# Last chunk of an attention and feed-forward kernel: two projection halves, one normalisation and matmuls without a reader

## The chip, the cores and the metric

The kernel runs on the 8 cores of one Trainium2 chip. Cores 0 to 3 are on one die, 4 to 7 on the other. Each core computes two of the sixteen sequences and none talks to another. Each has a TensorE (PE, matmuls), a VectorE (DVE), a ScalarE (ACT), a GpSimd (POOL) and a SyncE (SP), which here only starts DMAs. The metric is the device time of the slowest core in microseconds (us).

## What is computed

One pre-norm transformer block over x of shape 16 x 2048 x 1024. The attention mask is a Fenwick mask: query i sees a few near keys and the keys that lie a power of two behind it.

```
def reference(x, W_qkv, b_qkv, W_proj, b_proj, Win, bin_, W1, b1, W2, b2, Wout, bout):
    q, k, v = split_heads(layernorm(x) @ W_qkv + b_qkv)          # 16 heads of 64
    attn = softmax(where(fenwick_mask, q @ k.T * 64**-0.5, -inf))
    x = x + (attn @ v) @ W_proj + b_proj
    s = layernorm(x) @ Win + bin_                                # 1024 -> 64
    h = relu(s[..., None] * W1 + b1)                             # 64 x 16
    g = einsum('btmh,mh->btm', h, W2) + b2
    return x + g @ Wout + bout                                   # 64 -> 1024
```

## The kernel before

**Tiling.** A core's 2 x 2048 tokens are 16 chunks of 256, and each chunk is two tiles of 128 tokens. Chunks are numbered c, tiles t = 2c + i. In the last chunk the code calls z = 15 the chunk and t = 31 the last tile, so t - 1 is the other tile of that chunk and t - 2 and t - 3 are the tiles of the chunk before. Each engine has its own instruction stream, written out by hand, and goes through it strictly in that order; semaphores tie the streams together.

**One tile's way.** For every tile, `scores` (16 query-key blocks in 8 steps s), `exp_p` on ScalarE, `mask_p` on VectorE and `pv` on TensorE build the near part of the attention in the PSUM tile p_o. `far_add` (L1020) adds the far keys, one to three sets of scaled values that GpSimd made (`far_values`), by identity matmuls into the same p_o. `o_norm` on VectorE divides by the sum (a reciprocal at L481, a multiplication into s_obuf at L485). s_obuf is transposed, `proj` (L1029) multiplies it by W_proj in two halves g = 0 and 1 of 512 columns, and `resid1` on VectorE adds each half to x (L494), collects statistics (L497) and, after half 1, aggregates them (L500). `ln2_rstd` on ScalarE (L668, L671) makes the reciprocal deviation, and `ln2_norm` on VectorE (L507) writes the normalised tile into s_xn.

**The feed-forward part of a chunk.** `w_in` (L1047) multiplies the two transposed tiles by Win. `s_copy` on ScalarE (L735) takes the result out, `hidden` (L767) makes eight blocks of hidden units one after the other, `w_2` (L1055) sums them, `g_copy` (L774) takes the result out, and `w_out` multiplies by Wout; `resid2` on VectorE (L513) adds each of the four halves to x, and SP stores the tile.

**The last chunk.** It has a stream of its own on every engine. The output of tile t - 1 is transposed by a DMA into s_tmp. That of the last tile is transposed by TensorE: `last_transposes(0, ...)` (L1210) into the two score banks, from which ScalarE and VectorE each copy a half (`last_copy(0)`, L853 and L595) into s_tmp; `last_proj` (L1241) is its projection. The feed-forward part of chunk z - 1 runs in between: `w_in(z - 1)`, `s_copy`, `hidden` x8, `w_2(z - 1)`, `g_copy`, then three output halves into p_o (L1307) and the fourth at L1101. That of chunk z goes tile by tile: `w_in_tile` (L1217), `s_tile` (L858), `hidden_tile` and `hidden_half`, `w_2_tile` (L1224), `g_tile` (L870), `w_out_half` (L1230). The transposed s_xn that `w_in` reads comes by DMA from SP (`x2_t`, L294), except for the last tile, which `last_transposes(1, ...)` brings by way of TensorE.

ScalarE's stream at the end is: the last exp, `ln2_rstd(t-2)`, `last_copy(0)`, `s_copy(z-1)`, `hidden` 0 and 1, `ln2_rstd(t-1)`, `hidden` 2 to 7, `ln2_rstd(t)`, `g_copy(z-1)`, `s_tile(z,0)`, `last_copy(1)` and the tile-wise rest.

**Banks.** Three PSUM banks p_job serve all jobs in turn. The list `pool_jobs` fixes their order: job number n goes to bank n mod 3, and `take` makes TensorE wait until job n - 3 has been copied out. Jobs are named by kind (PJ a projection half, WI, W2 and WO the feed-forward matmuls), chunk and part.

Of the kernel before, what the change touches and what calls it, by code (L numbers as in the profile page):

```python
# [63 lines left out]
def pool_jobs():  # L64

    jobs = [("X1", 0, 0), ("X1", 0, 1)] + [("Q", 0, j) for j in range(3)]
    jobs += [("X1", 1, 0), ("X1", 1, 1), ("Q", 0, 3)] + [("Q", 1, j) for j in range(4)] + [("K", 0, j) for j in range(4)]
    jobs += [("K", 1, 0), ("K", 1, 1), ("V", 0, 0), ("V", 0, 1), ("K", 1, 2), ("K", 1, 3), ("V", 0, 2), ("V", 0, 3)]
    jobs += [("V", 1, 0), ("V", 1, 1), ("V", 1, 2), ("BP", 0, 0), ("BP", 0, 1), ("PJ", 0, 0), ("PJ", 0, 1), ("V", 1, 3)]
    for n in range(1, NIDX - 1):  # L70
        a, b, z = n + 1, n - 1, n - 2
        order = [("Q", a, 0), ("WO", z, 0), ("WO", z, 1), ("Q", a, 1), ("Q", a, 2), ("WO", z, 2), ("Q", a, 3),
                 ("WO", z, 3), ("K", a, 0), ("PJ", b, 2), ("PJ", b, 3), ("K", a, 1), ("K", a, 2), ("K", a, 3),
                 ("V", a, 0), ("WI", b, 0), ("V", a, 1), ("V", a, 2), ("PJ", n, 0),
                 ("PJ", n, 1), ("W2", b, 0), ("V", a, 3)]
        late = [("V", NIDX - 1, 2), ("V", NIDX - 1, 3)]
        jobs += [j for j in order if 0 <= j[1] < NIDX and j not in late]
    z = NIDX - 1
    jobs += [("WO", z - 2, 0), ("WO", z - 2, 1), ("V", z, 2), ("WO", z - 2, 2), ("V", z, 3), ("WO", z - 2, 3)]
    jobs += [("PJ", z - 1, 2), ("PJ", z - 1, 3), ("PJ", z, 0), ("PJ", z, 1), ("WI", z - 1, 0), ("PJ", z, 2), ("PJ", z, 3)]  # L80
    jobs += [("W2", z - 1, 0), ("WI", z, 0), ("WO", z - 1, 3), ("WI", z, 1), ("W2", z, 0), ("WO", z, 0), ("WO", z, 1)]
    jobs += [("W2", z, 1), ("WO", z, 2), ("WO", z, 3)]
    return jobs
# [6 lines left out]
def build_program():  # L90
# [29 lines left out]
    with st:  # L120
        wqkv = sbt("s_wqkv", NDC * 3 * C, BF16)
        wproj = sbt("s_wproj", NDC * C, BF16)
# [305 lines left out]
        def _(dve):  # L428
# [42 lines left out]
            def mask_p(s):  # L471
                w = 512 if qg_of(s // 8) else 256
                p0 = (s % 4) * 512
                dve.wait_ge(m_exp, s + 1)
                dve.tensor_tensor(pm[:, p0:p0 + w], pm[:, p0:p0 + w], mask[:, 0:w], OP.min).then_inc(m_mask)  # L475
# [26 lines left out]
            def ln2_norm(t):  # L502
                c, i = t // TPC, t % TPC
                dve.wait_ge(m_rs2, t + 1)
                if c:
                    dve.wait_ge(m_x2t[i], 16 * c)
                dve.tensor_scalar(xn2[:, i * C:(i + 1) * C], x_tile(c, i), mv2[:, 2 * i:2 * i + 1],  # L507
                                  rs2[:, i:i + 1], OP.subtract, OP.mult).then_inc(m_n2)
# [124 lines left out]
            resid1(t - 2, 1)  # L633
            for s in (14, 15):
                mask_p(S + s)
            ln2_norm(t - 2)
            resid1(t - 1, 0)
            o_norm(t)
            last_copy(0, view(tmp, VA_W + 512, (128, 4), (1, 128)))
            resid1(t - 1, 1)  # L640
            resid1(t, 0)
# [259 lines left out]
        def _(pe):  # L901
# [140 lines left out]
            def w_in(c):  # L1042
# [5 lines left out]
                                  start=(d == 0), stop=(d == NDC - 1))  # L1048
                m.then_inc(m_wi)

            def w_2(c):
                b = take("W2", c, 0)
                for ic in range(8):
                    pe.wait_ge(m_h, 8 * c + ic + 1)
                    m = pe.matmul(b[:, 0:CH], w2exp[:, ic * 128:(ic + 1) * 128], hid[:, ic * CH:(ic + 1) * CH],  # L1055
                                  start=(ic == 0), stop=(ic == 7))
                m.then_inc(m_w2)

            def w_in_tokens(c):
# [146 lines left out]
            def last_transposes(k, src, o):  # L1206

                for h in range(2):
                    for d in range(4):
                        t = pe.transpose(psc[h][:, :].bitcast(BF16)[:, d * 128:(d + 1) * 128],  # L1210
                                         src[:, o + (4 * h + d) * 128:o + (4 * h + d + 1) * 128], ident[:, :])
                    t.then_inc(m_ltr)
# [77 lines left out]
            for s in range(8, 12):  # L1290
                pv(S + s)
                scores(S + s + 4)
            proj(t - 1, 0, tmp)
            for s in range(12, 16):
                pv(S + s)
            far_add(t)
            proj(t - 1, 1, tmp)
            pe.wait_ge(m_exp, 8 * NTL)
            pe.wait_ge(m_on, t + 1)
            last_transposes(0, obuf, 0)  # L1300
            w_in(z - 1)
            last_proj(0)
            last_proj(1)
            w_2(z - 1)
            for j in range(3):
                pe.wait_ge(m_w2e, z)
                pe.matmul(po[:, j * 512:(j + 1) * 512], gaug[:, (j // 2) * 128:(j // 2 + 1) * 128],  # L1307
                          wout[:, (j % 2) * 512:(j % 2 + 1) * 512], start=True, stop=True).then_inc(m_wo)
# [8 lines left out]
            pe.wait_ge(m_ltd, 2)  # L1317
            w_in_tile(z, 1)
            w_2_tile(z, 0)
            pe.wait_ge(m_w2e, z + 1)  # L1320
            w_out_half(z, 0)
            w_out_half(z, 1)
            w_2_tile(z, 1)
            pe.wait_ge(m_w2e, z + 2)
            w_out_half(z, 2)
            w_out_half(z, 3)
# [49 lines left out]
```

## Time and profile before

| | us |
|---|---|
| median of 3 runs | 677.35 |
| lowest and highest | 676.7 and 678.18 |
| profiled execution, span of the slowest core (6) | 673.8 |
| spans of the other seven cores | 670.8 to 673.1 |
| TensorE busy on core 6 | 635.6 |
| VectorE, ScalarE, GpSimd busy on core 6 | 486.7, 379.3, 344.0 |

The span runs from a core's first instruction to its last. For the profiled execution the page gives the span alone; the median of the runs lies 3.55 us above it, and the running time outside the span is taken to be that. Times in the rows are counted from the start of a core's own span. A row of the timeline gives the start, the duration of the whole group to the end of its last member, the engine, the line, the operation, what is written and what is read, shapes, the count, and in brackets the idle time ahead of it and what ended that. Matmuls are pipelined, so that the last one's drain is part of a group's duration and a next group can start before it. Line numbers in the rows are those of the kernel before.

### The profile page before, as it was taken

The page shows a single profiled execution, that of the slowest core. Times are in us where ns is not written, and L with a number is a line of the kernel's source. Part 1 is how long each engine was busy: PE and PEld are TensorE (multiplying, and loading weights), DVE is VectorE, ACT ScalarE, POOL GpSimd, SP SyncE. Part 2 cuts the span into 40 slices and gives each one's busy share as a digit, 9 for nine tenths or more (in the row PEclk, how much of TensorE's full clock was granted, in tenths as well). Part 3 has the DMA queues.
Part 4 walks back from the last instruction along what each step waited for, and adds up shares of the span by engine and source line. Part 5 has one row for each costly group of instructions (what it writes and reads, how often), then busy time and mean ns, then how long its engine had stood idle before and what let it go on. Part 6 is the DMA issues. An engine that isn't in the chain of part 4 may idle for free.

```text
span 673.8 us, 18495 instructions; the slowest of 8 cores (670.8 to 673.8 us)
## 1 busy us (share of the span) xinstructions
PE 635.6 (94%) x5978; PEld 445.1 (66%) x5978; DVE 486.7 (72%) x816; ACT 379.3 (56%) x897; POOL 344.0 (51%) x469
## 2 busy tenths in 40 slices
PE   1999699999999999999999999999999999999895
PEld 1685276676767777676767667676767767676453
DVE  4314558787786978889686767677687978886876
ACT  2254255747475665647565575757565574746544
POOL 4000344355276685869764041427356585989500
PEclk9999899999999999999999999999999999999996
DMA  8999922544444353354545446354544444433323
GB/s 183 169 166 202 161 48 49 97 125 80 157 81 144 91 96 121 71 156 80 141 95 95 142 97 140 70 152 95 158 80 116 106 60 147 96 95 48 87 57 141
DMA packets 142188, 75.74 MB, mean 112 GB/s; under 512 B 129359, under 2 KB 129487, under 8 KB 142096
## 3 DMA queue, kind: packets, MB, share of 16 engines
q1 hardware_dynamic: 136368, 65.58, 41.1%
q0 software_dynamic: 5728, 8.98, 8.9%
q8 instruction: 52, 0.85, 0.5%
q14 instruction: 40, 0.33, 0.2%
HBM read 35.29 MB, written 16.78 MB: 77 GB/s over the span
## 4 chain that ended last, share of the span: by engine, by line
PE 73%; DMA 10%; DVE 6%; issue 4%; another core or an unknown queue 3%; ACT 3%; SPq 1%; POOL 1%; DVEq 0%; ACTq 0%; POOLq 0%
PE p_job L936 27%; PE p_job L1029 13%; PE p_job L952 12%; DMA s_wqkv<-wqkv 7%; PE p_sc L970 7%; PE p_o L990 4%; PE p_o L1020 3%; DVE s_ebuf L467 3%; DMA s_oT<-s_obuf 3%; PE p_job L1101 2%; PE p_o L1009 2%; ACT s_pm L719 1%; PE p_job L1066 1%; PE p_job L1084 1%
## 5 line engine op out<-in xcount | busy, mean ns | idle before, releaser
L404 POOL TENSOR_TENSOR s_tmp<-s_vaug,s_sct 128x264 bf16<-128x264 bf16 x248 | 166.8, 706 | 180.7 <-PE p_o L1020 179.1
L936 PE MATMUL p_job<-s_xT,s_wqkv 128*128 128x256 bf16 x2048 | 242.6, 273 | 0.9 <-ACT s_qT L692 0.7
L475 DVE TENSOR_TENSOR s_pm<-s_pm,s_mask 128x512 bf16<-128x512 bf16 (+1 forms) x256 | 141.0, 552 | 122.3 <-ACT s_pm L719 120.7
L936 PEld LDWEIGHTS p_job<-s_xT,s_wqkv 128*128 128x128 bf16 x2048 | 194.7, 98 | 25.5 <-issue 2.3
L719 ACT ACTIVATE s_pm<-p_sc 128x512 bf16<-128x512 f32 (+1 forms) x256 | 147.8, 581 | 61.2 <-PE p_o L990 47.1
L381 POOL TENSOR_TENSOR s_x<-s_x,s_bpb 128x256 f32<-128x256 f32 x128 | 103.1, 839 | 107.3 <-DVE s_bpb L580 69.1
L952 PE MATMUL p_job<-s_wqkv,s_xT 128*128 128x512 bf16 x512 | 120.7, 379 | 1.0 <-DVE s_x L513 0.9
L1029 PE MATMUL p_job<-s_wproj,s_oT 128*128 128x512 bf16 x480 | 114.7, 382 | 4.4 <-DMA s_oT<-s_obuf 4.4
L970 PE MATMUL p_sc<-s_qZ,s_kT 128*128 128x256 bf16 x496 | 95.9, 273 | 1.2 <-ACT s_pm L719 1.1
L692 ACT ACTIVATE s_qT<-p_job,s_col 128x256 bf16<-128x256 f32 x128 | 53.6, 470 | 68.8 <-PE p_job L936 66.9
L952 PEld LDWEIGHTS p_job<-s_wqkv,s_xT 128*128 128x128 bf16 x512 | 46.9, 97 | 47.5 <-issue 1.6
L700 ACT ACTIVATE s_kT<-p_job,s_col 128x256 bf16<-128x256 f32 x128 | 53.5, 470 | 39.0 <-PE p_job L936 38.2
L1029 PEld LDWEIGHTS p_job<-s_wproj,s_oT 128*128 128x128 bf16 x480 | 43.1, 98 | 48.1 <-issue 5.8
L990 PE MATMUL p_o<-s_vaug,s_pm 128*128 128x66 bf16 x992 | 71.6, 193 | 3.2 <-DVE s_obuf L485 1.7
L990 PEld LDWEIGHTS p_o<-s_vaug,s_pm 128*128 128x128 bf16 x992 | 62.1, 98 | 18.4 <-issue 8.9
L467 DVE TENSOR_TENSOR s_ebuf<-s_qT,s_kT 128x1024 bf16<-128x1024 bf16 x68 | 65.8, 977 | 0.2 <-issue 0.2
L970 PEld LDWEIGHTS p_sc<-s_qZ,s_kT 128*128 128x128 bf16 x496 | 44.8, 98 | 31.1 <-issue 2.2
L711 ACT ACTIVATE s_vaug<-p_job 128x512 bf16<-128x512 f32 x64 | 37.9, 592 | 48.4 <-PE p_job L952 39.9
L767 ACT ACTIVATE s_hid<-s_sdup,s_col 128x256 bf16<-128x256 bf16 x120 | 62.1, 590 | 2.2
L497 DVE BATCH_NORM_STATS2 s_bs<-s_x 128x6 f32<-128x512 f32 x64 | 44.4, 694 | 6.6
L494 DVE TENSOR_TENSOR s_x<-p_job,s_x 128x512 f32<-128x512 f32 x64 | 43.6, 682 | 6.5 <-PE p_job L1029 5.9
L485 DVE TENSOR_TENSOR s_obuf<-p_o,s_rec 128x1152 bf16<-128x1152 f32 x32 | 43.4, 1357 | 5.8 <-DVE s_rec L481 5.7
(113 smaller groups left out, 515.4 us busy)
## 6 DMA issues: line engine op xcount, KB each, us to landing
s_x<-x SPq DMA_DIRECT2D x32, 512.0 KB, 3.9
y<-s_x SPq DMA_DIRECT2D x31, 512.0 KB, 3.1
s_qZ<-s_qT SPq DMA_DIRECT2D x60, 128.0 KB, 2.9
s_wqkv<-wqkv POOLq DMA_DIRECT2D x3, 2048.0 KB, 34.8
s_wproj<-wproj POOLq DMA_DIRECT2D x1, 2048.0 KB, 64.7
s_xT<-s_xn SPq DMA_TRANSPOSE x59, 3.1
s_bpb<-bproj SPq DMA_DIRECT2D x1, 512.0 KB, 15.8
y<-s_x SPq DMA_DIRECT2D x2, 256.0 KB, 2.1
```

The source lines that it names most:

```text
L381: pool.tensor_add(xq, xq, bpb[:, g * 256:(g + 1) * 256]).then_inc(m_xb)
L404: pool.tensor_mul(far_set(t, j, w0, 4 * SLOT), vaug[:, v0 + w0:v0 + w0 + 4 * SLOT], view(sct, (t % TPC) * 48 + j * 16 + 4 * g, (1, 4), (0, ...
L467: dve.tensor_mul(view(ebuf, (e % 3) * C, (128, NDC), (1, 128)), view(qT, (t % TPC) * 128, (CH, NDC), (1, 128)), view(kT, kcol(0, u), (RING ...
L475: dve.tensor_tensor(pm[:, p0:p0 + w], pm[:, p0:p0 + w], mask[:, 0:w], OP.min).then_inc(m_mask)
L692: act.activation(qT[:, d * CH:(d + 1) * CH], bank_of("Q", c, j)[:, k * CH:(k + 1) * CH], AF.Identity, bias=col[:, BQ + d:BQ + d + 1], scal ...
L719: act.activation(pm[:, (s % 4) * 512:(s % 4) * 512 + w], psc[s % 2][:, 0:w], AF.Exp, bias=-8.0, scale=0.125).then_inc(m_exp)
L767: act.activation(hid[:, ic * CH:(ic + 1) * CH], sdup[:, :], AF.Relu, bias=col[:, B1 + ic:B1 + ic + 1], scale=col[:, W1 + ic:W1 + ic + 1]). ...
L936: t = pe.matmul(b[:, k * CH:(k + 1) * CH], wqkv[:, w:w + 128], xT[:, x0:x0 + CH], start=(k == 0 and d == 0), stop=(k == 1 and d == NDC - 1))
L952: t = pe.matmul(b[:, :], xT[:, x0:x0 + 128], wqkv[:, w:w + 512], start=(d == 0), stop=(d == NDC - 1))
L970: m = pe.matmul(psc[s % 2][:, d * 256:(d + 1) * 256], kT[:, k0:k0 + 128], qZ[:, z0:z0 + 256], start=(d == 0), stop=(d == nd - 1))
L990: m = pe.matmul(po[:, o0:o0 + SLOT], pm[:, p0:p0 + 128], vaug[:, v0:v0 + SLOT], start=(h % HPB == 0 and d == 0), stop=(not far_of(t) and ( ...
L1029: m = pe.matmul(b[:, :], oT[:, d * 128:(d + 1) * 128], wproj[:, d * C + g * 512:d * C + (g + 1) * 512], start=(d == 0), stop=(d == NDC - 1))
```

## The change

Four things move or are added, all in the last chunk.

- On TensorE both projection halves of tile t - 1 move: half 0 from ahead of `pv` 12 to 15 to behind `far_add(t)`, half 1 from ahead of the transposes of the last output to behind them.
- `w_in(z - 1)` moves from ahead of `last_proj(0)` to behind it, and the list of jobs is changed to match.
- On VectorE `o_norm(t)` moves ahead of `ln2_norm(t - 2)` and `resid1(t - 1, 0)`.
- `keep_warm(n)` is new: n matmuls of 128 x 512 into the score bank p_sc0, which nobody reads. One stands behind each of the parts 4, 5 and 6 of `w_2(z - 1)`, three behind its end, three behind `w_2_tile(z, 0)` and two behind `w_2_tile(z, 1)`: eleven in all. Its operands are the identity and a part of W_proj, both long loaded.

```diff
@@ -77,7 +77,7 @@
         jobs += [j for j in order if 0 <= j[1] < NIDX and j not in late]
     z = NIDX - 1
     jobs += [("WO", z - 2, 0), ("WO", z - 2, 1), ("V", z, 2), ("WO", z - 2, 2), ("V", z, 3), ("WO", z - 2, 3)]
-    jobs += [("PJ", z - 1, 2), ("PJ", z - 1, 3), ("PJ", z, 0), ("PJ", z, 1), ("WI", z - 1, 0), ("PJ", z, 2), ("PJ", z, 3)]
+    jobs += [("PJ", z - 1, 2), ("PJ", z - 1, 3), ("PJ", z, 0), ("PJ", z, 1), ("PJ", z, 2), ("WI", z - 1, 0), ("PJ", z, 3)]
     jobs += [("W2", z - 1, 0), ("WI", z, 0), ("WO", z - 1, 3), ("WI", z, 1), ("W2", z, 0), ("WO", z, 0), ("WO", z, 1)]
     jobs += [("W2", z, 1), ("WO", z, 2), ("WO", z, 3)]
     return jobs
@@ -633,9 +633,9 @@
             resid1(t - 2, 1)
             for s in (14, 15):
                 mask_p(S + s)
+            o_norm(t)
             ln2_norm(t - 2)
             resid1(t - 1, 0)
-            o_norm(t)
             last_copy(0, view(tmp, VA_W + 512, (128, 4), (1, 128)))
             resid1(t - 1, 1)
             resid1(t, 0)
@@ -1048,12 +1048,19 @@
                                   start=(d == 0), stop=(d == NDC - 1))
                 m.then_inc(m_wi)
 
+            def keep_warm(n):
+
+                for _ in range(n):
+                    pe.matmul(psc[0][:, :], ident[:, :], wproj[:, 0:512], start=True, stop=True)
+
             def w_2(c):
                 b = take("W2", c, 0)
                 for ic in range(8):
                     pe.wait_ge(m_h, 8 * c + ic + 1)
                     m = pe.matmul(b[:, 0:CH], w2exp[:, ic * 128:(ic + 1) * 128], hid[:, ic * CH:(ic + 1) * CH],
                                   start=(ic == 0), stop=(ic == 7))
+                    if 3 < ic < 7:
+                        keep_warm(1)
                 m.then_inc(m_w2)
 
             def w_in_tokens(c):
@@ -1290,18 +1297,19 @@
             for s in range(8, 12):
                 pv(S + s)
                 scores(S + s + 4)
-            proj(t - 1, 0, tmp)
             for s in range(12, 16):
                 pv(S + s)
             far_add(t)
-            proj(t - 1, 1, tmp)
+            proj(t - 1, 0, tmp)
             pe.wait_ge(m_exp, 8 * NTL)
             pe.wait_ge(m_on, t + 1)
             last_transposes(0, obuf, 0)
+            proj(t - 1, 1, tmp)
+            last_proj(0)
             w_in(z - 1)
-            last_proj(0)
             last_proj(1)
             w_2(z - 1)
+            keep_warm(3)
             for j in range(3):
                 pe.wait_ge(m_w2e, z)
                 pe.matmul(po[:, j * 512:(j + 1) * 512], gaug[:, (j // 2) * 128:(j // 2 + 1) * 128],
@@ -1317,10 +1325,12 @@
             pe.wait_ge(m_ltd, 2)
             w_in_tile(z, 1)
             w_2_tile(z, 0)
+            keep_warm(3)
             pe.wait_ge(m_w2e, z + 1)
             w_out_half(z, 0)
             w_out_half(z, 1)
             w_2_tile(z, 1)
+            keep_warm(2)
             pe.wait_ge(m_w2e, z + 2)
             w_out_half(z, 2)
             w_out_half(z, 3)
```

TensorE, from the last `scores` to `w_2(z - 1)`, before (L1029 is `proj(t - 1, 0)` and then `proj(t - 1, 1)`, L990 `pv`, L1210 the transposes, L1241 `last_proj`):

```order
L1029 MATMUL p_job<-s_wproj,s_tmp 128x512 x8
L990 MATMUL p_o<-s_vaug,s_pm 128x66 x16
L1020 MATMUL p_o<-s_ebuf,s_ident 128x396 x2
...
L1029 MATMUL p_job<-s_wproj,s_tmp 128x512 x8
L1210 MATMUL p_sc<-s_ident,s_obuf 128x128 x8
L1047 MATMUL p_job<-s_xT,s_win 128x256 x8
L1241 MATMUL p_job<-s_wproj,s_tmp 128x512 x16
L1055 MATMUL p_job<-s_hid,s_w2exp 128x256 x8
```

And now, in the changed kernel (its L1217 are the transposes, its L1248 `last_proj`):

```order
L990 MATMUL p_o<-s_vaug,s_pm 128x66 x16
L1020 MATMUL p_o<-s_ebuf,s_ident 128x396 x2
...
L1029 MATMUL p_job<-s_wproj,s_tmp 128x512 x8
L1217 MATMUL p_sc<-s_ident,s_obuf 128x128 x8
L1029 MATMUL p_job<-s_wproj,s_tmp 128x512 x8
L1248 MATMUL p_job<-s_wproj,s_tmp 128x512 x8
L1047 MATMUL p_job<-s_xT,s_win 128x256 x8
L1248 MATMUL p_job<-s_wproj,s_tmp 128x512 x8
```

Between the transposes and `w_in(z - 1)` (L1047) there was nothing; now two groups of eight 512-column matmuls stand there.

VectorE, behind the last two masks, before:

```order
L475 TENSOR_TENSOR s_pm<-s_pm,s_mask 128x512 x2
L507 TENSOR_SCALAR s_xn<-s_x,s_mv,s_rs 128x1024
L494 TENSOR_TENSOR s_x<-p_job,s_x 128x512
L497 BN_STATS s_bs<-s_x 128x6
L481 RECIPROCAL s_rec<-p_o 128x18
L485 TENSOR_TENSOR s_obuf<-p_o,s_rec 128x1152
L595 COPY s_tmp<-p_sc 128x512
```

And now:

```order
L475 TENSOR_TENSOR s_pm<-s_pm,s_mask 128x512 x2
L481 RECIPROCAL s_rec<-p_o 128x18
L485 TENSOR_TENSOR s_obuf<-p_o,s_rec 128x1152
L507 TENSOR_SCALAR s_xn<-s_x,s_mv,s_rs 128x1024
L494 TENSOR_TENSOR s_x<-p_job,s_x 128x512
L497 BN_STATS s_bs<-s_x 128x6
L595 COPY s_tmp<-p_sc 128x512
```

`o_norm(t)` (L481, L485) has passed the normalisation of tile t - 2 (L507) and the first residual half of tile t - 1 (L494, L497). The streams of ScalarE, GpSimd and SP are as they were.

## Rows read from the trace of the kernel before

**Rows 1.** Spans and mean granted clock of a core, slowest core.

```profile
core 6: 673.8 us, clock 0.987
```

**Rows 2.** Timeline of TensorE, core 6, the last 35 us.

```profile
639.81 0.27 PE L1020 MATMUL p_o<-s_tmp,s_ident 128*128 128x264 bf16 x1
...
645.93 1.89 PE L1029 MATMUL p_job<-s_wproj,s_tmp 128*128 128x512 bf16 x8
...
648.25 0.62 PE L990 MATMUL p_o<-s_vaug,s_pm 128*128 128x66 bf16 x8 [0.19 <-DVE s_pm L475]
...
649.61 0.61 PE L1020 MATMUL p_o<-s_qT,s_ident 128*128 128x396 bf16 x3
...
652.61 0.61 PE L1210 MATMUL p_sc<-s_ident,s_obuf 128*128 128x128 bf16 x8 [0.66 <-DVE s_obuf L485]
653.05 1.04 PE L1047 MATMUL p_job<-s_xT,s_win 128*128 128x256 bf16 x8
...
660.97 0.81 PE L1307 MATMUL p_o<-s_wout,s_gaug 65*128 65x512 bf16 x3 [1.27 <-ACT s_gaug L774]
...
662.31 0.76 PE L1210 MATMUL p_sc<-s_ident,s_xn 128*128 128x128 bf16 x8
...
669.37 1.01 PE L1230 MATMUL p_job<-s_wout,s_gaug 65*128 65x512 bf16 x2 [0.71 <-ACT s_gaug L870]
```

**Rows 3.** Timeline of VectorE, core 6, the same stretch.

```profile
640.19 0.27 DVE L481 RECIPROCAL s_rec<-p_o 128x18 f32<-128x18 f32 x1 [0.62 <-PE p_o L1020]
...
648.55 0.81 DVE L507 TENSOR_SCALAR s_xn<-s_x,s_mv,s_rs 128x1024 bf16<-128x1024 f32 x1
...
650.68 0.25 DVE L481 RECIPROCAL s_rec<-p_o 128x18 f32<-128x18 f32 x1
651.11 1.36 DVE L485 TENSOR_TENSOR s_obuf<-p_o,s_rec 128x1152 bf16<-128x1152 f32 x1 [0.17 <-DVE s_rec L481]
...
658.04 0.68 DVE L494 TENSOR_TENSOR s_x<-p_job,s_x 128x512 f32<-128x512 f32 x1
...
659.62 0.21 DVE L500 BATCH_NORM_AGGREGATE s_mv<-s_bs 128x2 f32<-128x12 f32 x1
```

**Rows 4.** Timeline of ScalarE, core 6, the feed-forward part of chunk z - 1.

```profile
654.24 0.47 ACT L735 ACTIVATE s_sdup<-p_job,s_col 128x256 bf16<-128x256 f32 x1 [0.56 <-PE p_job L1047]
654.87 1.09 ACT L767 ACTIVATE s_hid<-s_sdup,s_col 128x256 bf16<-128x256 bf16 x2
...
656.14 0.20 ACT L671 ACTIVATE s_rs<-s_lv 128x1 f32<-128x1 f32 x1
656.25 3.04 ACT L767 ACTIVATE s_hid<-s_sdup,s_col 128x256 bf16<-128x256 bf16 x6
...
660.36 0.47 ACT L774 ACTIVATE s_gaug<-p_job,s_col 64x256 bf16<-64x256 f32 x1
```

**Rows 5.** SP's timeline, then the time from issue to landing of its transposes.

```profile
649.50 9.99 SPq L294 DMA_TRANSPOSE s_xT<-s_xn  x2
...
DMA to landing us min/median/max: 3.1/3.1/3.2
```

**Rows 6.** Timeline of TensorE, core 5.

```profile
649.93 0.61 PE L1210 MATMUL p_sc<-s_ident,s_obuf 128*128 128x128 bf16 x8 [0.66 <-DVE s_obuf L485]
...
660.81 1.06 PE L1210 MATMUL p_sc<-s_ident,s_xn 128*128 128x128 bf16 x8
...
668.19 1.01 PE L1230 MATMUL p_job<-s_wout,s_gaug 65*128 65x512 bf16 x2 [0.71 <-ACT s_gaug L870]
```

**Rows 7.** Timeline of TensorE, core 0.

```profile
659.13 0.61 PE L1210 MATMUL p_sc<-s_ident,s_xn 128*128 128x128 bf16 x8
...
666.05 1.01 PE L1230 MATMUL p_job<-s_wout,s_gaug 65*128 65x512 bf16 x2 [0.71 <-ACT s_gaug L870]
```

**Rows 8.** Busy time by stretch: PE, PEld, DVE, ACT, POOL, clock, DMA; cores 5, 6, 0.

```profile
657.00:658.00 1.00, 0.04 (x1) 0.00 (x0) 0.23 (x2) 0.66 (x3) 0.00 (x0) 0.91 1.08 205
...
662.00:663.00 1.00, 1.00 (x14) 0.68 (x11) 0.74 (x2) 0.57 (x2) 0.00 (x0) 0.82 0.00 0
...
663.00:664.00 1.00, 0.53 (x2) 0.35 (x3) 1.00 (x7) 0.99 (x3) 0.00 (x0) 0.60 0.34 139
```

## The prediction

> **What bounds the kernel now.** I read the spans first: core 6 ends last, at 673.8 us [rows 1], and its execution is the one whose rows follow. The median of the runs is 3.55 us above that span, so I add changes of the span to 677.35. All edits lie in the last chunk, so only its last 30 us count, and there the question in each view is which engine another one waits for.
>
> Up to the last output the path goes through VectorE: `pv` 14 and 15 start at 648.25, released by the masks [rows 2], then come `far_add(t)` and `o_norm(t)`, and the transposes of the last output at 652.61 are released by s_obuf. From there two chains run side by side to the same place. The residual chain is `last_proj`, `resid1(t, 1)` at 658.04, the aggregate at 659.62 [rows 3], `ln2_rstd(t)`. The hidden chain is `w_in(z-1)` at 653.05 [rows 2], `s_copy` at 654.24, two hidden blocks at 654.87, `ln2_rstd(t-1)` with its second half at 656.14, and six hidden blocks that end at 656.25 + 3.04 = 659.29 [rows 4]. Both meet on ScalarE, in whose stream `g_copy(z-1)` stands behind both; it starts at 660.36. The hidden chain was ready first, by 659.62 + 0.21 - 659.29 = 0.54 us. TensorE is held by `g_copy`: its three output matmuls wait 1.27 us for it and start at 660.97, the last transposes follow at 662.31, and the last output matmuls start at 669.37 [rows 2].
>
> **Part 1, the two projection halves.** In the kernel before, half 0 runs at 645.93 in a time in which `pv` 14 is waiting for its mask anyway: after it, `pv` 14 still waits 0.19 us for VectorE [rows 2]. VectorE's order up to that mask is unchanged, so moving half 0 away brings `far_add(t)` forward by nothing. What is bought there is zero; what is paid is the half's own time later. Eight matmuls of 512 columns at 2.4 GHz are 8 x 0.213 = 1.71 us, and the row's 1.89 us is that plus the last one's drain. Behind `far_add`, from about 650.05, half 0 takes the place that half 1 had, until about 651.8, in the wait for `o_norm(t)`. Half 1 now comes behind the transposes, and that is on TensorE's path: +1.72 us for everything behind it.
>
> **Part 2, the last output normalised first.** The last far matmul ends at 649.61 + 0.61 = 650.22. One tile earlier the reciprocal starts 0.11 us after such an end (639.81 + 0.27 = 640.08, and 640.19) [rows 2, 3], so it can start at 650.33 where it started at 650.68: -0.35 us, the part that the statistics ahead of it cost. The transposes then start at 652.61 - 0.35 = 652.26. `ln2_norm(t-2)`, which ran at 648.55, now follows s_obuf's 1.36 us, which start at 651.11 - 0.35 = 650.76: so at about 652.05, and it ends 0.81 us later, at 652.86. Before, SP issued its transposing DMA at 649.50, 0.14 after it ended at 649.36, with 3.1 to 3.2 us to landing [rows 3, 5]; now that is 653.00 and it lands at about 656.1. It was ready for `w_in` with 0.4 us to spare, and that cover is gone: had `w_in` kept its place it would now be waited for 3 us.
>
> **Part 3, `w_in(z-1)` behind `last_proj(0)`.** TensorE: transposes at 652.26 (0.44 from start to start, 652.61 to 653.05 [rows 2]), half 1 from 652.70, `last_proj(0)` from 654.42 (its copies by ScalarE and VectorE are done by 654.6, of which the second is wanted only at 655.3), `w_in` from 656.14 if the DMA has landed. That is 3.09 us later than 653.05, and the landing at 656.1 is just in time (a slip there adds to all that follows). So `s_copy` starts at 654.24 + 3.09 = 657.33, and the whole row of ScalarE moves with it: `ln2_rstd(t-1)`'s second half at 656.14 + 3.09 = 659.23, the last hidden block ends at 659.29 + 3.09 = 662.38 [rows 4]. The bank waits of the new job list are no term: each wants a residual that is over a microsecond old.
>
> **Who waits for that.** VectorE's `ln2_norm(t-1)` needs the 659.23, and `resid1(t, 1)` is queued behind it. It starts about 0.4 after that second half's start, takes 0.7 to the next, so `resid1(t, 1)` moves from 658.04 to about 660.3 and the aggregate from 659.62 to about 661.9 [rows 3]. ScalarE is free for `ln2_rstd(t)` only at 662.3. From the start of its first half to `g_copy` are 0.44 us as before, which gives `g_copy` at 662.72: +2.36 us against 660.36. Before, the residual chain ended last at this place; now the hidden chain does. The three output matmuls move to 663.33, the last transposes to 662.31 + 2.36 = 664.67. The DMA for `w_in_tile(z, 0)` behind `ln2_norm(t-1)` is issued at about 660.6 and lands at 663.7 [rows 5], before its reader at 664.0, so it adds nothing.
>
> **Part 4, the matmuls without a reader.** At 2.4 GHz three are 0.64 us and two 0.43. Those within `w_2` lie in the pitch of the hidden blocks, 3.04 / 6 = 0.51 us each [rows 4]; three behind it fit into the wait for `g_copy`, of which 0.9 us are left; two fit into the last wait, 0.71 us [rows 2]. Price zero while the clock is full. At 1.2 GHz 128 columns cost (1.06 - 0.61) / 8 = 0.056 us more each [rows 6, 7], so 512 cost 0.22 more: a spacer is 0.44, three are 1.3 and two 0.87, and they stick out by about 0.4 at each place. What they may give back is the clock of the tail. From the last transposes to the last output matmuls core 6 took 669.37 - 662.31 = 7.06 us, its clock falling in 662 to 663 (0.82); core 0 took 666.05 - 659.13 = 6.92, its clock falling in 663 to 664 (0.60) [rows 2, 7, 8]. With a full clock throughout I estimate 6.0: the two output matmuls 0.4 less, the eight of `w_2_tile(z, 1)` 0.45 less, the rest bound by ScalarE and VectorE. Core 5 shows an early fall: 0.91 in 657 to 658, in the wait for `g_copy`. From first to last transposes it took 660.81 - 649.93 = 10.88 us where core 6 took 9.70, and 7.38 after, 18.26 in all against 16.76 [rows 2, 6, 8].
>
> Core 6 in the profile loses its clock after a stretch in which TensorE mostly waits for hidden blocks. The Trainium skill, "TensorE: Matmul & The Clock Gate", Part 1, says that the throttled clock is the default and that activity releases it. By that rule alone the spacers hold the clock and the tail is 6.0 us; that is the rival "full clock" below, and rows 8 agree in so far as all three falls lie in or just behind such waits.
>
> **The sum on core 6.** To the last transposes: -0.35 + 1.72 (half 1) + 1.72 (`last_proj(0)` ahead of `w_in`) = +3.09 for the hidden chain, less the 0.54 by which it was early and some 0.2 of ScalarE's wait that falls away, = +2.36. Tail: from -1.06 (full clock; also some 0.2 less behind it for the last residuals) to +0.15 (clock lost as before, spacers sticking out). So +1.1 to +2.5 for the span. I take the middle, +1.8, as core 0 and core 6 lie at the unheld end and nothing yet shows the other: 677.35 + 1.8 = 679.15.
>
> **Rivals.** First, **full clock** on all cores: +1.1, 678.4; as above. Second, **an early fall all the same**: the wait for hidden blocks is as long as before, and half of it has no spacer. From the fall on, the spacers stick out, three output matmuls and the rest take double: +1.8 us to the last transposes by core 5's 10.88 - 9.70 and the spacers' 0.6, and 7.38 + 0.5 behind. On a core as late as core 6 that is some +5, 682.4; on one as early as core 5 +2.4, 679.7. Third, **not slower**: the runs' slowest core may usually be one that loses the clock early and starts late. Such a core would take 18.26 us before; after, with a full clock, 12.41 to the last transposes (664.67 - 652.26) and 6.0 - 0.2 behind, 18.2, less the 0.35: -0.4, so 677.0. It decides that way if the cores whose clock falls early are those that end last; against it, core 6 ended last with a late fall. Fourth, **faster**: the late `w_in` costs nothing, since ScalarE catches up, and the clock holds. Then -0.35 and the 18.26 - 16.76 = 1.50 of an early fall that is spared on the last core remain: -1.85, 675.5. The hidden row of ScalarE, busy from 654.87 to 659.29 [rows 4], speaks against it: there is no slack in it to catch up with.
>
> **Chances.** Forecast with its spread 0.50; early fall 0.20; not slower 0.17; faster 0.13. A measurement of this kernel can tell about 0.2%, 1.35 us, from no change. Faster by more: 0.13. Within: 0.17 plus the part of the forecast's case below 678.7, 0.11, so 0.28. Slower: 0.59. The range reaches from 677.0 to 681.6, which leaves out the faster case and the upper part of the early fall.
>
> **What the changed profile would show.** Half 0 behind `far_add` and a wait of TensorE of some 2 us ahead of `pv` 14 (part 1). The reciprocal 0.1 us after the last far matmul (part 2). `w_in` some 3.9 us after the transposes' start, where it was 0.44 (part 3), and first to last transposes 12.4 us instead of 9.70, with `g_copy` right behind the hidden blocks. The clock in the last 8 us (part 4). If first to last transposes stays under 11 us, the hidden chain did not bind, and I am wrong; if it is 12.4 and the time is still no longer, the clock paid for it.

## The result, and the profile after

| | before | after |
|---|---|---|
| median of 6 runs, us | 677.46 | 679.84 |
| lowest | 676.7 | 678.91 |
| ratio, 95% interval | | 1.0045 (1.0033 to 1.0057) |
| slowest core's span in the profile | 673.8 (core 6) | 677.6 (core 0) |

One of the six runs before, at 704.25 us, is in a slower state, in which the cores of one die show a lower granted clock, and every ratio here compares fast runs alone. The change costs about 0.45%, which is 3.0 us, or 2.2 to 3.9 us by the interval; the two medians lie 2.4 us apart. The forecast was +1.8 us, with +1.1 to +2.5 on core 6 as its own spread. The sign came as forecast. The 0.45% lies above that spread, though the low end of the interval reaches into it.

The slowest core is now core 0. Its TensorE timeline, by the same columns as [rows 2] (L1217 are both the transposes, by their source, and L1237 the last output matmuls):

```profile
647.70 0.62 PE L990 MATMUL p_o<-s_vaug,s_pm 128*128 128x66 bf16 x8 [1.74 <-DVE s_pm L475]
...
650.35 2.73 PE L1029 MATMUL p_job<-s_wproj,s_tmp 128*128 128x512 bf16 x7 [0.22 <-issue]
652.92 0.61 PE L1217 MATMUL p_sc<-s_ident,s_obuf 128*128 128x128 bf16 x8
...
656.82 1.04 PE L1047 MATMUL p_job<-s_xT,s_win 128*128 128x256 bf16 x8
...
664.80 1.47 PE L1315 MATMUL p_o<-s_wout,s_gaug 65*128 65x512 bf16 x3
...
666.78 0.61 PE L1217 MATMUL p_sc<-s_ident,s_xn 128*128 128x128 bf16 x8
...
671.54 1.05 PE L1231 MATMUL p_job<-s_hid,s_w2exp 128*128 128x128 bf16 x8
...
673.31 0.59 PE L1237 MATMUL p_job<-s_wout,s_gaug 65*128 65x512 bf16 x2 [0.28 <-ACT s_gaug L870]
```

`w_in` (L1047) stands 3.90 us behind the transposes where it stood 0.44 behind. From first to last transposes are 13.86 us, where [rows 2] had 9.70. From there to the last output matmuls are 6.53, where it was 7.06. ScalarE on the same core shows the hidden chain, to be read against [rows 4]:

```profile
658.01 0.47 ACT L735 ACTIVATE s_sdup<-p_job,s_col 128x256 bf16<-128x256 f32 x1 [4.01 <-PE p_job L1047]
658.63 1.09 ACT L767 ACTIVATE s_hid<-s_sdup,s_col 128x256 bf16<-128x256 bf16 x2
...
660.02 3.04 ACT L767 ACTIVATE s_hid<-s_sdup,s_col 128x256 bf16<-128x256 bf16 x6
...
663.88 0.47 ACT L774 ACTIVATE s_gaug<-p_job,s_col 64x256 bf16<-64x256 f32 x1 [0.43 <-PE p_job L1060]
```

ScalarE now waits 4.01 us for `w_in`, then goes through the hidden blocks without a pause, and `g_copy` waits for the end of `w_2`. The spacer matmuls are in front of that end at half clock on this core.

Two things were not in the forecast. The first is a new loss of the clock. The busy time by stretch of core 0 (columns as in [rows 8]):

```profile
648.00:649.00 1.00, 0.96 (x10) 0.69 (x11) 0.00 (x0) 0.00 (x0) 0.00 (x0) 1.00 0.00 0
649.00:650.00 1.00, 1.00 (x5) 0.56 (x5) 0.00 (x0) 0.00 (x0) 0.00 (x0) 0.53 0.00 0
650.00:651.00 1.00, 0.78 (x3) 0.38 (x3) 0.59 (x2) 0.00 (x0) 0.00 (x0) 0.50 0.00 0
```

It falls to 1.2 GHz in the microsecond from 649.00, over 1 us behind the wait ahead of `pv` 14 that the moved half 0 leaves empty (1.74 us where 0.19 stood). Half 0 then runs at half clock and is itself what the transposes wait for. Pv 14 to transposes takes 5.22 us here against 4.36 before; it is 5.2 us on cores 0, 2 and 3, and 4.0 on the other five.

The second is the transposing DMA of tile t - 2. On core 4:

```profile
643.98 0.62 PE L990 MATMUL p_o<-s_vaug,s_pm 128*128 128x66 bf16 x8 [1.75 <-DVE s_pm L475]
...
648.00 0.61 PE L1217 MATMUL p_sc<-s_ident,s_obuf 128*128 128x128 bf16 x8 [0.33 <-DVE s_obuf L485]
...
653.43 1.03 PE L1047 MATMUL p_job<-s_xT,s_win 128*128 128x256 bf16 x8 [1.37 <-DMA s_xT<-s_xn]
```

`w_in` waits 1.37 us for it, and on the six cores where it is waited for the wait is 1.13 to 1.66 us. It took 3.1 us to land in [rows 5]; here it takes 3.7 to 4.9 on all eight cores.

### The profile page after: what moved, and what is told of

Read it like the earlier page. It is cut to its first block, busy times and chain, and to the rows that moved or that the text cites. A ratio compares the mean times of both kernels' runs of the same rounds, so it can differ in the third digit from the quotient of the medians.

```text
span 677.6 us, 18452 instructions; the slowest of 8 cores (673.4 to 677.6 us)
## 1 busy us (share of the span) xinstructions
PE 633.8 (94%) x5924; PEld 445.6 (66%) x5989; DVE 487.8 (72%) x816; ACT 379.2 (56%) x897; POOL 343.4 (51%) x469
## 4 chain that ended last, share of the span: by engine, by line
PE 74%; DMA 9%; DVE 5%; issue 4%; ACT 3%; another core or an unknown queue 3%; SPq 1%; POOL 1%; DVEq 0%; ACTq 0%; POOLq 0%
PE p_job L936 28%; PE p_job L1029 14%; PE p_job L952 11%; DMA s_wqkv<-wqkv 7%; PE p_sc L970 7%; PE p_o L990 4%; PE p_o L1020 3%; DVE s_ebuf L467 3%; DMA s_oT<-s_obuf 2%; PE p_job L1108 2%; PE p_o L1009 2%; ACT s_pm L719 1%; PE p_job L1073 1%; PE p_job L1091 1%
## 5 line engine op out<-in xcount | busy, mean ns | idle before, releaser
L952 PE MATMUL p_job<-s_wqkv,s_xT 128*128 128x512 bf16 x478 | 113.6, 379 | 3.1 <-DVE s_x L513 0.9
L1029 PE MATMUL p_job<-s_wproj,s_oT 128*128 128x512 bf16 x452 | 108.9, 383 | 7.2 <-DMA s_oT<-s_obuf 5.4
L990 PE MATMUL p_o<-s_vaug,s_pm 128*128 128x66 bf16 x992 | 71.7, 193 | 5.2 <-DVE s_pm L475 3.4
L990 PEld LDWEIGHTS p_o<-s_vaug,s_pm 128*128 128x128 bf16 x992 | 62.1, 98 | 20.4 <-issue 10.9
L1029 PEld LDWEIGHTS p_job<-s_wproj,s_oT 128*128 128x128 bf16 x480 | 43.1, 98 | 48.9 <-issue 7.1
L497 DVE BATCH_NORM_STATS2 s_bs<-s_x 128x6 f32<-128x512 f32 x64 | 44.4, 694 | 6.6
L494 DVE TENSOR_TENSOR s_x<-p_job,s_x 128x512 f32<-128x512 f32 x64 | 43.6, 681 | 7.3 <-PE p_job L1029 7.2
L485 DVE TENSOR_TENSOR s_obuf<-p_o,s_rec 128x1152 bf16<-128x1152 f32 x32 | 43.4, 1357 | 5.8 <-DVE s_rec L481 5.7
```

Of the source, the lines that this page charges most:

```text
L952: t = pe.matmul(b[:, :], xT[:, x0:x0 + 128], wqkv[:, w:w + 512], start=(d == 0), stop=(d == NDC - 1))
L990: m = pe.matmul(po[:, o0:o0 + SLOT], pm[:, p0:p0 + 128], vaug[:, v0:v0 + SLOT], start=(h % HPB == 0 and d == 0), stop=(not far_of(t) and ( ...
L1029: m = pe.matmul(b[:, :], oT[:, d * 128:(d + 1) * 128], wproj[:, d * C + g * 512:d * C + (g + 1) * 512], start=(d == 0), stop=(d == NDC - 1))
```

## The experiments

The theory was that the change is slower because `w_in(z-1)`, and with it the hidden chain, comes late. The rivals were that the spacers stick out, that the new fall of the clock is the loss, and that the slow DMA is. Since core-to-core times upstream of the last chunk differ from run to run, each kernel is also read by two intervals of its own trace on all eight cores: `pv` 14 to the first transposes, and those to the last output matmuls.

| kernel | ratio to before (interval) | pv 14 to transposes | first to last transposes | last part | mean of 8 cores, pv 14 to last output |
|---|---|---|---|---|---|
| before | 1 | 4.36 | 9.7 (6 cores), 10.88 (2) | 6.6 to 7.4 | 21.4 |
| after | 1.0045 (1.0033, 1.0057) | 4.0 (5), 5.2 (3) | 13.8 to 15.4 | 6.54 | 25.3 |
| e1 spacers | 0.9983 (0.9971, 0.9996) | 4.36 | 9.7 (8) | 6.54 | 20.6 |
| e3 w_in late | 1.0047 (1.0029, 1.0064) | 4.36 | 12.0 to 13.0 | 7.37 | 24.3 |
| e4 o_norm first | 1.0069 (1.0045, 1.0093) | 4.02 | 14.1 to 15.4 | 6.8 to 7.4 | 26.4 |
| e9 o_norm second | 1.0011 (0.9998, 1.0024) | 4.02 | 9.7 (3), 10.5 to 10.9 (5) | 6.8 to 7.4 | 21.6 |
| e2 halves, o_norm second | 1.0028 (1.0015, 1.0041) | 4.0 (2), 5.2 (6) | 11.4 (5), 12.6 (3) | 6.6 to 7.4 | 23.8 |
| e5 after, no spacers | 1.0073 (1.0051, 1.0095) | 4.0 (6), 5.2 (2) | 13.9 to 15.6 | 7.37 | 26.9 |
| e6 after, o_norm second | 1.0033 (1.0015, 1.0051) | 4.0 (6), 5.2 (2) | 12.63 (7), 13.87 (1) | 6.54 | 23.6 |
| e7 after, spacers early | 1.0028 (1.0013, 1.0044) | 4.01 (8) | 12.7 to 14.5 | 6.53 | 24.0 |
| e8 o_norm second, spacers | 0.9977 (0.9965, 0.9988) | 4.02 | 9.7 (8) | 6.54 | 20.3 |

The last column follows the ratios: e5 is 5.5 us above before in it and 4.9 us in time, e8 1.1 below and 1.6 below in time. A core "falls early" here when its clock falls between the first and the last transposes. Each kernel has one profile, so how many of its cores fall is one draw.

**e1, the spacers alone.** The definition of `keep_warm` is left out of the cut.

```diff
             def w_2(c):
...
+                    if 3 < ic < 7:
+                        keep_warm(1)
...
             w_2(z - 1)
+            keep_warm(3)
...
             w_2_tile(z, 0)
+            keep_warm(3)
...
             w_2_tile(z, 1)
+            keep_warm(2)
```

> The kernel before with the eleven matmuls without a reader alone. Theory (the change is slower because w_in(z-1) comes late; the spacers themselves pay): first to last transposes stays at 9.7 us on every core, no core shows the early fall (10.88 us), last transposes to last output matmuls takes 6.5 us instead of 6.9 to 7.4, time 0.4 to 1.5 us below before. Rival (the spacers stick out and are the loss): first to last transposes over 10.2 us, time 1 us or more above before.

All eight cores show 9.68 to 9.70 us from first to last transposes and 6.53 or 6.54 after; the granted clock stays at 1 in both. The time is 0.17% below before. On core 5, which ended last:

```profile
655.51 0.61 PE L1217 MATMUL p_sc<-s_ident,s_obuf 128*128 128x128 bf16 x8 [0.66 <-DVE s_obuf L485]
...
665.21 0.61 PE L1217 MATMUL p_sc<-s_ident,s_xn 128*128 128x128 bf16 x8
...
671.75 0.59 PE L1237 MATMUL p_job<-s_wout,s_gaug 65*128 65x512 bf16 x2 [0.28 <-ACT s_gaug L870]
```

The spacers are not the loss; they are the one part of the change that pays by itself.

**e10 and e11, the spacers in two groups.** One kernel (e10) keeps the six in and behind `w_2(z-1)`, the other (e11) the five behind the two `w_2_tile`. The edit of e10, seen from e1:

```diff
             w_2_tile(z, 0)
-            keep_warm(3)
...
             w_2_tile(z, 1)
-            keep_warm(2)
```

> The kernel before with the six spacers in and behind w_2(z-1) alone. Theory: these hold the clock where it fell early, so first to last transposes is 9.7 us on all eight cores, and the late fall stays as in the kernel before: last transposes to last output matmuls 6.6 to 7.1 us. Rival (all eleven are needed for either): some cores still at 10.5 to 10.9 us.

> The kernel before with the five spacers behind the two w_2_tile alone. Theory: on cores without an early fall the last part takes 6.5 us instead of 6.9; the early fall stays on some cores (2 of 8 in the kernel before, 4 of 8 with o_norm second), with 10.5 to 10.9 us from first to last transposes, and on those the spacers run at half clock and do not shorten the last part below 7.4 us. Rival (the spacers in the tail do all of it): no early fall anywhere.

With the first six alone all eight cores have 9.7 us, and the last part is 6.6 to 6.9 (one run, 677.1 us): the early fall is gone and the late one stays. With the last five alone six cores have 9.7 and 6.5, but cores 0 and 3 fall early and take 10.9 and 7.5 (one run, 677.5 us; before 678.2). Each group holds the clock where it stands. The six in and behind `w_2(z-1)` are in e1, e8 and e10, and none of their 24 cores falls early; in the kernel before, e9 and e11, which lack them, nine of 24 do. A tail group on a core already at half clock costs 0.1 us (7.46 against 7.37).

**e3, `w_in` late alone.** The change of the list of jobs is left out of the cut.

```diff
+            last_proj(0)
             w_in(z - 1)
-            last_proj(0)
             last_proj(1)
```

> The kernel before with w_in(z-1) behind last_proj(0) alone (and the job list to match). Theory: w_in starts 1.72 us later, the hidden chain had 0.54 us to spare, so first to last transposes goes from 9.7 to about 10.9 to 11.2 us and the time rises by 1 to 1.5 us. Rival (the place of w_in is hidden, the loss is the clock or the spacers): 9.7 us and no change.

`w_in` moved not by 1.72 but by 2.50 us, as core 7's TensorE shows:

```profile
654.11 0.61 PE L1210 MATMUL p_sc<-s_ident,s_obuf 128*128 128x128 bf16 x8 [0.66 <-DVE s_obuf L485]
655.33 1.89 PE L1241 MATMUL p_job<-s_wproj,s_tmp 128*128 128x512 bf16 x8 [0.62 <-ACT s_tmp L853]
657.05 1.04 PE L1047 MATMUL p_job<-s_xT,s_win 128*128 128x256 bf16 x8
...
666.10 1.06 PE L1210 MATMUL p_sc<-s_ident,s_xn 128*128 128x128 bf16 x8
```

In the kernel before, `w_in` filled the time in which `last_proj(0)` waits for the copies of the transposes. That place is now an idle 0.62 us. The clock fell 8 to 11 us behind the first transposes on all eight cores. Core 7, whose clock fell last, shows what the late `w_in` costs before that: 11.99 us from first to last transposes against 9.7. The other cores reach up to 12.98, and the last part is 7.37 on all of them. So the place of `w_in` is worth 0.47% by itself, some 2.3 us of it on the path and the rest through the clock. The price in the expectation was too low, and the direction is the theory's.

**e4 and e9, `o_norm(t)` first or second.**

```diff
+            o_norm(t)
             ln2_norm(t - 2)
             resid1(t - 1, 0)
-            o_norm(t)
```

> The kernel before with o_norm(t) ahead of ln2_norm(t-2) and resid1(t-1,0) alone. Theory: pv 14 to the transposes gets 0.35 us shorter (4.36 to 4.0), but w_in, still ahead of last_proj(0), now waits for the transposing DMA of tile t-2: with 3.1 us to landing it starts 3.9 us after the transposes where it was 0.44, so first to last transposes is 13 us or a little more, time +2.5 to +3.5 us. If the DMA itself takes longer than 3.1 us when it is issued this late (3.7 to 4.9 us in the changed kernel), 13.7 to 14.9 us. Rival (the DMA is slow only in company of the moved matmuls): landing stays 3.1 us.

```diff
             ln2_norm(t - 2)
+            o_norm(t)
             resid1(t - 1, 0)
-            o_norm(t)
```

> The kernel before with ln2_norm(t-2) left first, and o_norm(t) ahead of resid1(t-1,0) only. Theory: the 0.35 us of the earlier reciprocal are had without the late DMA: pv 14 to the transposes 4.0 us instead of 4.36, landing 3.1 us, w_in 0.44 us after the transposes, first to last transposes 9.7 us, time 0.35 us below before, which is at the edge of what can be measured. Rival (resid1(t-1,0) late makes the residual chain late): first to last transposes over 10 us and no gain.

Both gain the 0.34 us from `pv` 14 to the transposes, on all cores. In e4 TensorE pays for it at once, here on core 3:

```profile
657.58 1.87 PE L1047 MATMUL p_job<-s_xT,s_win 128*128 128x256 bf16 x8 [3.34 <-DMA s_xT<-s_xn]
```

It waits 3.34 us though the DMA lands after 3.1 us. The clock falls within 0.6 us of the end of that wait on six cores, and 1.3 us behind it on a seventh; `w_in` runs at half clock here, 1.87 us instead of 1.04. That makes 14.1 to 15.4 us to the last transposes where 13 were expected, and 4.7 us in time. In e9 `ln2_norm(t-2)` keeps its place, w_in stands at 0.45 to 0.47 us, and nothing is paid. Its time is still not below before: five of its eight cores fell early (10.5 to 10.9 us) against two of eight in the kernel before. One profile each does not tell whether that is the edit's doing or the draw of a run, and the ratio, 1.0011, holds 1.

**e2, the halves alone.** `o_norm(t)` stands second, since it would otherwise stand behind `resid1(t-1, 0)`, which now waits for half 0.

```diff
-            proj(t - 1, 0, tmp)
             for s in range(12, 16):
                 pv(S + s)
             far_add(t)
-            proj(t - 1, 1, tmp)
+            proj(t - 1, 0, tmp)
...
             last_transposes(0, obuf, 0)
+            proj(t - 1, 1, tmp)
             w_in(z - 1)
```

> The kernel before with both projection halves moved as in the change, o_norm(t) ahead of resid1(t-1,0) only (else it would wait for the moved half 0), w_in(z-1) still ahead of last_proj(0), no spacers. Theory (half 1 behind the transposes is 1.72 us on the path): w_in 2.16 us after the transposes instead of 0.44, both chains 1.72 us later, first to last transposes 11.4 us with a full clock, landing of the transposing DMA 3.1 us since it is issued as early as before; time about 1.2 to 2 us above before. Second question: the wait of 1.7 us ahead of pv 14 that the moved half 0 leaves. If it drops the clock, pv 14 to the transposes is 5.2 us on such cores, else 4.0 us. Rival (the halves are free, the loss is w_in and the late DMA): 9.7 us.

`w_in` stands at 2.17 us and first to last transposes takes 11.4 us on five cores: +1.72, as half 1's row says. On six cores half 0 ran at half clock. Core 1:

```profile
645.03 0.61 PE L990 MATMUL p_o<-s_vaug,s_pm 128*128 128x66 bf16 x8 [1.75 <-DVE s_pm L475]
...
647.25 3.16 PE L1029 MATMUL p_job<-s_wproj,s_tmp 128*128 128x512 bf16 x8
650.25 0.61 PE L1210 MATMUL p_sc<-s_ident,s_obuf 128*128 128x128 bf16 x8
```

So half 1 costs 1.72 us of path, and the wait that half 0 leaves costs another 1.2 on six of eight cores. The time is 1.9 us above before, within the expected 1.2 to 2.

**e5, the changed kernel without its spacers.** The definition of `keep_warm` goes too.

```diff
-                    if 3 < ic < 7:
-                        keep_warm(1)
...
             w_2(z - 1)
-            keep_warm(3)
...
             w_2_tile(z, 0)
-            keep_warm(3)
...
             w_2_tile(z, 1)
-            keep_warm(2)
```

> The changed kernel without the eleven matmuls without a reader. Theory: last transposes to last output matmuls goes back from 6.5 to 6.9 to 7.4 us, and first to last transposes stays within 0.5 us where the clock holds and grows on cores where it falls early; time 0.5 to 1.5 us above the changed kernel. Rival (the spacers stick out at the half clock and are part of the loss): time below the changed kernel.

The time is 0.73% above before, 0.28% above the changed kernel's ratio; the two intervals just touch, and the last column has 26.9 us against 25.3. All cores fall in the wait for hidden blocks or behind the late `w_in`, the last part is 7.37 on all eight, and first to last transposes reach 15.6. The spacers earn in the changed kernel too; what the change lost, they had already lessened.

**e6, the changed kernel with the early DMA.** `ln2_norm(t-2)` goes back ahead of `o_norm(t)`.

```diff
+            ln2_norm(t - 2)
             o_norm(t)
-            ln2_norm(t - 2)
             resid1(t - 1, 0)
```

> The changed kernel, but with ln2_norm(t-2) left ahead of o_norm(t), so that the transposing DMA is issued 3.4 us earlier; o_norm(t) stays ahead of resid1(t-1,0). Theory: landing 3.1 us, w_in waits for nothing and starts 3.9 us after the transposes, first to last transposes 12.7 to 12.9 us with a full clock instead of 13.9 to 14.5, time 0.8 to 1.5 us below the changed kernel, that is still 1 us or more above before. Rival (the DMA's wait is hidden by the hidden chain's slack): no change against the changed kernel.

Landing is 3.1 us on all cores, no wait of `w_in` is left, and first to last transposes is 12.63 us on the seven cores whose clock held between them. Core 0:

```profile
648.70 0.61 PE L1217 MATMUL p_sc<-s_ident,s_obuf 128*128 128x128 bf16 x8 [0.33 <-DVE s_obuf L485]
652.59 1.04 PE L1047 MATMUL p_job<-s_xT,s_win 128*128 128x256 bf16 x8
...
661.32 0.61 PE L1217 MATMUL p_sc<-s_ident,s_xn 128*128 128x128 bf16 x8
```

Its ScalarE:

```profile
655.79 3.04 ACT L767 ACTIVATE s_hid<-s_sdup,s_col 128x256 bf16<-128x256 bf16 x6
658.74 0.19 ACT L668 ACTIVATE s_lv<-s_mv 128x1 f32<-128x1 f32 x1
...
659.39 0.47 ACT L774 ACTIVATE s_gaug<-p_job,s_col 64x256 bf16<-64x256 f32 x1 [0.18 <-PE p_job L1060]
```

This is the forecast's case almost to the number (12.41). In time it is 0.33% above before against 0.45%; the intervals overlap, so the times alone do not tell the two apart. In the traces it is 23.6 us against 25.3 in the last column. Of these 1.6 us, 1.2 are `w_in` starting earlier, and 0.5 are falls of the clock on fewer cores. The rival (a wait hidden by slack) is out.

**e7, six spacers in the wait ahead of `pv` 14.**

```diff
             for s in range(12, 16):
+                if s == 14:
+                    pe.wait_ge(m_exp, 8 * NTL)
+                    keep_warm(6)
                 pv(S + s)
```

> The changed kernel with six more matmuls without a reader in the wait of 1.7 us ahead of pv 14. Theory: no core shows a granted clock under 1 between pv 14 and the transposes, and pv 14 to the transposes is 4.0 us on all eight cores instead of 5.2 on three of them; time 0.3 to 0.9 us below the changed kernel. Rival (the fall there comes from something else): some cores still at 5.2 us.

Core 3 (L1054 are the spacers):

```profile
645.50 1.46 PE L1054 MATMUL p_sc<-s_wproj,s_ident 128*128 128x512 bf16 x6 [0.46 <-ACT s_pm L719]
646.79 0.60 PE L990 MATMUL p_o<-s_vaug,s_pm 128*128 128x66 bf16 x8
...
648.59 1.89 PE L1029 MATMUL p_job<-s_wproj,s_tmp 128*128 128x512 bf16 x8
650.80 0.61 PE L1217 MATMUL p_sc<-s_ident,s_obuf 128*128 128x128 bf16 x8 [0.33 <-DVE s_obuf L485]
```

`pv` 14 to the transposes takes 4.01 us on all eight cores, and no core has a granted clock under 1 there. The wait of 1.75 us stood in four kernels (after, e2, e5, e6), and 13 of their 32 cores fell behind it; in the other nine, with 0.2 us or with spacers in its place, none of 72 did. So the wait was what let the clock fall. The DMA's landing is also shorter here, 3.1 to 3.6 us, which had not been expected. Three cores still fall early, in the wait for hidden blocks. The time is 0.28% above before against the changed kernel's 0.45%, and the intervals overlap; the gain shows in the traces, 24.0 us against 25.3.

**e8, what pays put together.** The spacers of e1 and the order of e9, no matmul group moved.

```diff
             ln2_norm(t - 2)
+            o_norm(t)
             resid1(t - 1, 0)
-            o_norm(t)
...
             w_2(z - 1)
+            keep_warm(3)
```

> The kernel before with the eleven spacers and with o_norm(t) ahead of resid1(t-1,0), ln2_norm(t-2) left first; no matmul group moved. Theory (the parts add up): pv 14 to the transposes 4.0 us, first to last transposes 9.7 us on every core, last transposes to last output matmuls 6.5 us, so 0.7 us less than before on a core with a late fall and 2.3 us less on one with an early fall; time 0.7 to 2 us below before. Rival (the slowest core is set upstream of the last chunk and hides it): within 0.2% of before.

The three stretches take 4.02, 9.7 and 6.54 us on all eight cores. Core 1, which ended last:

```profile
650.19 0.61 PE L990 MATMUL p_o<-s_vaug,s_pm 128*128 128x66 bf16 x8 [0.20 <-DVE s_pm L475]
...
654.21 0.61 PE L1217 MATMUL p_sc<-s_ident,s_obuf 128*128 128x128 bf16 x8 [0.33 <-DVE s_obuf L485]
...
663.91 0.61 PE L1217 MATMUL p_sc<-s_ident,s_xn 128*128 128x128 bf16 x8
...
670.45 0.59 PE L1237 MATMUL p_job<-s_wout,s_gaug 65*128 65x512 bf16 x2 [0.28 <-ACT s_gaug L870]
```

The time is 0.9977 of before, interval 0.9965 to 0.9988: faster than both kernels. Of the 1.1 us in the last column, 0.34 come from `o_norm(t)` and the rest from the clock.

**Why the DMA lands late.** In the traces, an instruction fetch shares the DMA engines with it. The DMA view of the changed kernel on core 4 from 648 to 654 us (queue, packets, MB, share; then issues and the time to landing):

```profile
q8 instruction: 1, 0.02, 1.2%
...
s_xT<-s_xn SPq DMA_TRANSPOSE x1, 4.6
```

The fetch of q8 lies between 650.5 and 651.0, amid the transposes' packets, and a trickle of 30 of their packets follows it, from 651.5 to 653.0. On cores 1, 2, 5 and 7 of the changed kernel the fetch also lies amid the packets, and landing takes 4.9, 3.7, 4.3 and 4.8 us. The second such DMA on core 4, from 656 to 663 us, has no fetch beside it and lands after 3.1 us. In the kernel before the fetch lies at 653.5 on core 6, after the landing; in e4, with the DMA as late but TensorE standing still, at 658.0, also after, and landing is 3.1 on all cores. In e7, with six more matmuls upstream, core 0 has it at 655.0 and lands after 3.1. On core 3 of e7 it lies at 651.5, ahead of the packets, and landing takes 3.6. (The small fetch of q14 lies just ahead of the packets in e4 and on both cores of e7, so it does not do this by itself.)

The same holds for the transposing DMA of tile t - 2 on all eight cores of all thirteen kernels, before and after included. The fetch starts amid its packets 16 times, on every core of the changed kernel and of e5, and landing takes 3.7 to 4.9. It starts between issue and first packet on six cores of e7, and landing takes 3.5 to 3.6. In the other 82 it lies elsewhere, and landing takes 3.0 to 3.2. Two rivals are out: a late issue alone (e4: as late, and 3.1 on all cores), and the company of the moved matmul groups alone (cores 0 and 6 of e7: 3.1). But no run moved the fetch and nothing else, so that it is the cause is likely and not shown.

## Why the prediction came out as it did

**Right: no gain from moving half 0 away, and what half 1 costs.** Half 0 had been hidden in the wait for a mask, which grew from 0.19 to 1.75 us without it; e2 measures +1.72 us for half 1 (11.4 against 9.7).

**Right: the 0.35 us of the earlier reciprocal.** 4.36 to 4.02, in e4, e9 and e8.

**Right: `w_in` 3.9 us behind the transposes and the hidden chain as the new bound.** 3.90 us on cores 0 and 2 of the changed kernel and on all of e6; 12.63 us where I had worked out 12.41. The 0.22 that was missing is the end of `w_2`: I let `g_copy` follow the last hidden block and `ln2_rstd(t)` alone, and it waits for the last matmul of `w_2` as well (0.18 us in e6, where it starts 0.65 us behind `ln2_rstd(t)` instead of the 0.44 of the sum; 0.43 us of wait on core 0 of the changed kernel, with spacers at half clock).

**Missed: part 1, "what is bought there is zero", was only half the account.** I listed a 2 us wait ahead of `pv` 14 as a sign to look for, and gave it no price. It drops the clock on three of eight cores (six of eight in e2) and half 0 then takes 3.2 us instead of 1.9, in front of the transposes: +0.86 us there in place of -0.34. e7 shows it by taking the wait away. My early-fall rival looked for the fall only in the wait for hidden blocks; there it came too, on cores 0, 2 and 4 (a mean clock of 0.86, 0.53 and 0.79 in the first microsecond under 1), in spite of the spacers there.

**Missed: the term of part 2 for the DMA.** I took 3.1 to 3.2 us to landing from before and wrote that a slip there adds to all that follows; it slipped by 0.6 to 1.8 us, and six cores wait 1.13 to 1.66 us. In the mean of eight cores `w_in` starts 1.2 us late by it. With 0.05 us to spare in the sum, the range of that term should have been open upward.

**Mis-sized: the tail at a full clock.** 6.54 us on all cores of every kernel with all eleven spacers, where I had estimated 6.0. The eight matmuls of `w_2_tile(z, 1)` take 1.05 us at full clock too, so the 0.45 us that I booked for them was not the clock's. Core 5 of e1:

```profile
669.21 0.87 ACT L864 ACTIVATE s_hid<-s_sdup,s_col 128x128 bf16<-128x128 bf16 x2
669.65 0.49 DVE L607 TENSOR_SCALAR s_hid<-s_hid 128x128 bf16<-128x128 bf16 x4
669.98 1.05 PE L1231 MATMUL p_job<-s_hid,s_w2exp 128*128 128x128 bf16 x8
```

The last hidden blocks are done at 670.08 and 670.14, early in the row of matmuls, so these do not hold the later ones. Each of the eight has a semaphore wait ahead of it in the stream; what spaces them out no run isolates. A full clock is worth 0.38 us over core 0's 6.92, and 0.83 over an early fall's 7.37.

**The sum.** The expected +2.36 us at the last transposes became +4.4 in the mean of eight cores (18.74 us from `pv` 14 against 14.35). The working gives 4.01 + 12.41 = 16.42 for these 18.74. The other 2.3 are 0.22 at `g_copy`, 0.46 for the fall behind the empty wait (three cores, 1.2 each), 1.18 for the late DMA, and 0.46 for the falls among the hidden blocks (three cores, 1.2 each). The last part gives 0.5 back (6.54 against 7.0). That is +3.9, the upper end of the 2.2 to 3.9 us that the timed ratio allows. The slowest core also depends on what the eight cores do upstream of all this.

So the direction came out by the forecast's mechanism, the late `w_in`, which e3 and e6 show. That 679.84 lies in the stated range is in part luck: the range had room above the sum for an early fall, which three cores had, and the late DMA and the fall behind the empty wait, neither of which had a price in the forecast, filled it further.

## What to carry to other kernels

Before a group is moved out of a wait, ask what the wait becomes: an empty wait of 1.7 us took TensorE's clock with it on 13 of 32 cores, 1.2 us each time. Group moves on one engine also take filler from the place they leave (`w_in` had hidden 0.6 us of copy time), and when a long serial chain on another engine (here eight hidden blocks) starts from a matmul, that matmul comes first. Test a bundle by its parts: of this one, the spacers and one of the moves on VectorE make the kernel 0.23% faster, and with the other moves it is 0.45% slower.

## What the runs showed of the hardware

The granted clock of TensorE (2.4 GHz at 1, 1.2 at 0.5) fell 0.6 to 1.5 us behind the end of a wait of 1.75 us, and on some cores only: three of eight in the changed kernel, six in e2, two in e5 and two in e6. Why on these cores and not on the others, no run shows. The Trainium skill, "TensorE: Matmul & The Clock Gate", Part 1, says that activity releases the throttle; e1, e7, e10 and e11 agree, place by place: spacers hold it where they stand and do nothing for another place. The same spacers did not always hold it where `w_in` came late and TensorE had waited for one hidden block after another before the first of them: seven of 24 cores fell early there (three in the changed kernel, one in e6, three in e7), against eight of eight without spacers (e5). While the clock is full they cost nothing that the traces show. Where it had already fallen, the last part took 0.1 us longer with them (e11), and `g_copy` of the changed kernel waited 0.43 us instead of 0.18.

A transposing DMA of 0.26 MB landed 3.0 to 3.2 us after its issue where the q8 fetch lay away from it, after 3.5 to 3.6 us where the fetch lay between its issue and its first packet, and after 3.7 to 4.9 us where it lay amid its packets.
